# A shift table broadcast through diagonals and a matmul with ones, instead of transposes of a broadcast column

## What was changed

The column of -L is spread in another way. VectorE multiplies the identity with NL of a block's three heads, which gives three diagonals [128, 3 x 128] in one of two buffers `dg`. TensorE multiplies an all-ones matrix with them: one float32 matmul of 384 columns per block, into one of two banks. ACT copies each bank to NM, and VectorE copies none. Blocks 0 to 7 are handed out while `shifts(1)` waits for its Exp, 8 to 15 while it waits for its Ln, and 16 to 25 after it; with `SPARE[0]` empty nothing is handed out in `shifts(0)`.

```diff
--- before.py
+++ after.py
@@ -425,24 +425,16 @@
     L, NL, top, total = (T[k] for k in ("L", "NL", "top", "total"))
     with ExitStack() as ctx:
         sem = lambda name: T["sem"]("s_" + name)
+        dg = ctx.enter_context(nc.sbuf_tensor("b_dg", [P, 2, HEADS, P], F32))
         ps = ctx.enter_context(nc.psum_tensor("b_ps", [P, 8, BANK], F32))
-        s_dve, s_z, s_exp, s_u, s_sum, s_ln, s_lin, s_nl, s_bc, s_act, s_vec = map(
-            sem, ("dve", "z", "exp", "u", "sum", "ln", "lin", "diag", "bc", "bank", "corr"))
+        s_dve, s_z, s_exp, s_u, s_sum, s_ln, s_lin, s_diag, s_bc, s_bank = map(
+            sem, ("dve", "z", "exp", "u", "sum", "ln", "lin", "diag", "bc", "bank"))
         block = ctx.enter_context(nc.Block())
         bc3 = lambda x, n: x.unsqueeze(2).to_broadcast([P, n, BANDS])
         edge, mid = T["edges"][:, 0:BANDS + 1], T["edges"][:, BANDS + 1:2 * BANDS + 1]
         cube = lambda x, n: x[:, 0:n * BANDS].rearrange("p (n k) -> p n k", k=BANDS)
-        RINGED = [7, 0, 1, 2, 3]
-        spread = [(b, min(4, first + nb - b), h) for first, nb in HALVES for b in range(first, first + nb, 4)
-                  for h in range(HEADS)]
-        early = sum(1 for b, _, _ in spread if b < HALVES[0][1])
-        by_act = [q < early or q % 2 == 0 for q in range(len(spread))]
-
-        def given(engine, q, copy, s_own):
-
-            b, nb, h = spread[q]
-            engine.wait_ge(s_bc, q + 1)
-            copy(NM[:, h, b * P:(b + nb) * P], ps[:, RINGED[q % 5], 0:nb * P]).then_inc(s_own, 1)
+        PAIRS = [7, 0]
+        SPARE = [[range(0)] * 2, [range(0, 8), range(8, 16)]]
 
         @block.sync
         def _(sp):
@@ -470,7 +462,15 @@
                     step(v.tensor_tensor(flat, flat, U[:, :, k, :], ALU.subtract))
             m.then_inc(s_u, 1)
 
-            def shifts(g):
+            def diagonals(blocks):
+                for q in blocks:
+                    if q >= 2:
+                        v.wait_ge(s_bc, q - 1)
+                    v.tensor_tensor(dg[:, q % 2], T["eye"][:].unsqueeze(1).to_broadcast([P, HEADS, P]),
+                                    NL[:, HEADS * q:HEADS * (q + 1)].unsqueeze(2).to_broadcast([P, HEADS, P]),
+                                    ALU.mult).then_inc(s_diag, 1)
+
+            def shifts(g, spare):
 
                 first, nb = HALVES[g]
                 n = nb * HEADS
@@ -493,41 +493,40 @@
                 step(v.tensor_tensor(cube(y, n), mid.unsqueeze(1).to_broadcast([P, n, BANDS]), bc3(tg, n),
                                      ALU.subtract))
                 v.tensor_scalar(y, y, 80.0, None, ALU.min).then_inc(s_lin, 1)
+                diagonals(spare[0])
                 v.wait_ge(s_ln, 2 * g + 1)
                 step(v.tensor_tensor(y, y, S, ALU.mult))
                 step(v.tensor_reduce(sg, cube(y, n), AX, ALU.add))
                 v.tensor_scalar(sg, sg, 0.5, None, ALU.max).then_inc(s_lin, 1)
+                diagonals(spare[1])
                 v.wait_ge(s_ln, 2 * g + 2)
                 step(v.tensor_tensor(Lg, sg, tg, ALU.add))
-                v.tensor_scalar(NLg, Lg, -1.0, None, ALU.mult).then_inc(s_nl, 1)
-
-            shifts(0)
-            shifts(1)
-            for q in range(early, len(spread)):
-                if not by_act[q]:
-                    given(v, q, v.tensor_copy, s_vec)
-            v.wait_ge(s_nl, 2)
+                step(v.tensor_scalar(NLg, Lg, -1.0, None, ALU.mult))
+
+            shifts(0, SPARE[0])
+            shifts(1, SPARE[1])
+            diagonals(range(16, NB))
 
         @block.scalar
         def _(a):
             a.wait_ge(s_z, 1)
             a.activation(value, value, ACT.Exp).then_inc(s_exp, 1)
+            def spread_out(blocks):
+                for q in blocks:
+                    a.wait_ge(s_bc, q + 1)
+                    a.copy(NM[:, :, q * P:(q + 1) * P], ps[:, PAIRS[q % 2], 0:HEADS * P].rearrange(
+                        "p (h i) -> p h i", h=HEADS)).then_inc(s_bank, 1)
+
             for g, (first, nb) in enumerate(HALVES):
                 n = nb * HEADS
                 y, sg = value[:, 0:n * BANDS], total[:, first * HEADS:(first + nb) * HEADS]
-                if g:
-                    for q in range(0, early // 2):
-                        given(a, q, a.copy, s_act)
                 a.wait_ge(s_lin, 2 * g + 1)
                 a.activation(y, y, ACT.Exp).then_inc(s_ln, 1)
-                if g:
-                    for q in range(early // 2, 3 * early // 4):
-                        given(a, q, a.copy, s_act)
+                spread_out(SPARE[g][0])
                 a.wait_ge(s_lin, 2 * g + 2)
                 a.activation(sg, sg, ACT.Ln).then_inc(s_ln, 1)
-            for q in range(3 * early // 4, len(spread)):
-                if by_act[q]:
-                    given(a, q, a.copy, s_act)
+                spread_out(SPARE[g][1])
+            spread_out(range(16, NB))
 
         @block.tensor
         def _(pe):
@@ -540,20 +539,12 @@
                                       U[:, j].rearrange("p k c -> p (k c)"), start=(j == 0), stop=(j == NB - 1),
                                       skip_group_check=True)
                 m.then_inc(s_sum, 1)
-            for q, (b, nb, h) in enumerate(spread):
-                if q in (0, early):
-                    pe.wait_ge(s_nl, 1 if q == 0 else 2)
-                if q >= 5:
-                    used = sum(by_act[0:q - 4])
-                    if by_act[q - 5]:
-                        pe.wait_ge(s_act, used)
-                    else:
-                        pe.wait_ge(s_vec, q - 4 - used)
-                for i in range(nb):
-                    n = HEADS * (b + i) + h
-                    m = pe.transpose(ps[:, RINGED[q % 5], i * P:(i + 1) * P], NL[:, n:n + 1].to_broadcast([P, P]),
-                                     T["eye"][:])
-                m.then_inc(s_bc, 1)
+            for q in range(NB):
+                pe.wait_ge(s_diag, q + 1)
+                if q >= 2:
+                    pe.wait_ge(s_bank, q - 1)
+                pe.matmul(ps[:, PAIRS[q % 2], 0:HEADS * P], T["ones"][:],
+                          dg[:, q % 2].rearrange("p h i -> p (h i)"), start=True, stop=True).then_inc(s_bc, 1)
 
 
 def merged_program(nc, t, T, slots, ys):
```

## What the kernel has to compute

```python
def _gat_head(h, node_adj, edge_adj, W, a):
    hW = h @ W
    hp = (node_adj > 0).astype(hW.dtype) @ hW
    hm = (node_adj < 0).astype(hW.dtype) @ hW
    e_plus = jax.nn.leaky_relu(jnp.concatenate([hp, hm], axis=1) @ a, ALPHA)[:, 0]
    e_minus = jax.nn.leaky_relu(jnp.concatenate([hm, hp], axis=1) @ a, ALPHA)[:, 0]
    att = jnp.where(edge_adj > 0, e_plus[None, :], NEG_INF)
    att = jnp.where(edge_adj < 0, e_minus[None, :], att)
    att = jax.nn.softmax(att, axis=1)
    return att * edge_adj @ hW
```

## Baseline

| what | value |
|---|---|
| time, median of 3 runs | 1620.14 us (1619.73 to 1620.92) |
| the profiled execution | 1619.73 us, span of the core 1617.9 us |
| mean granted TensorE clock | 0.931 |
| busy: TensorE, VectorE, ACT | 1434.0, 1058.9, 653.4 us |
| mask matmuls of the bands (L539) | 262.02 to 296.1 us |
| transposes (L554) | 78, between 296.1 and 310.33 us |
| copies to NM (L445) | 17 on ACT, 4 on VectorE, 296.77 to 310.74 us |
| first read of NM (L591) | 311.06 us |

### Profiler output for the unedited kernel

The page is one execution under the profiler, slowest core; times in us unless marked ns, Lnnn a source line. Parts: engine busy times, 40 slices in busy tenths (PEclk is TensorE's granted clock), DMA queues, the critical chain, the costliest instruction groups (busy, mean ns, idle before and its releaser), DMA issues. The chain is left out here.

```text
span 1617.9 us, 23247 instructions
## 1 busy us (share of the span) xinstructions
PE 1434.0 (89%) x9656; PEld 711.8 (44%) x9656; DVE 1058.9 (65%) x1465; ACT 653.4 (40%) x576; POOL 101.0 (6%) x109
## 2 busy tenths in 40 slices
PE   4898996699999999999895688899999898889992
PEld 4343336544444444444343433333333333467772
DVE  5555652688888888887376957777676664035653
ACT  3000000576776776776255211343334434433330
POOL 0000000000000000000000000000000004500256
PEclk9899997899999999999897859999999999989996
DMA  4575740422322322310102153000000002111233
GB/s 162 184 247 188 238 149 2 175 84 100 111 85 94 117 85 92 119 43 1 45 0 102 30 135 113 1 2 1 2 2 2 1 1 64 39 53 53 71 87 101
DMA packets 58588, 128.70 MB, mean 80 GB/s; under 512 B 6853, under 2 KB 43757, under 8 KB 54765
## 3 DMA queue, kind: packets, MB, share of 16 engines
q1 hardware_dynamic: 55149, 120.31, 22.4%
q0 software_dynamic: 3328, 6.82, 1.4%
HBM read 109.52 MB, written 13.76 MB: 76 GB/s over the span
## 5 line engine op out<-in xcount | busy, mean ns | idle before, releaser
L655 PE MATMUL m_G<-room,m_hw 128*128 128x512 f32 (+1 forms) x1092 | 442.6, 565 | 6.3 <-DVE room L597 6.3
L655 PEld LDWEIGHTS m_G<-room,m_hw 128*128 128x128 f32 x1092 | 208.5, 191 | 242.4 <-issue 225.8
L1625 DVE TENSOR_REDUCE t_pm<-t_M 128x1 f32<-128x512 f32 (+3 forms) x392 | 232.9, 631 | 108.2 <-PE t_M L1477 71.8
L1585 ACT ACTIVATE t_pt<-t_S 128x2048 f32<-128x2048 f32 (+1 forms) x110 | 168.5, 1532 | 298.9 <-PE t_S L1530 182.4
L313 PE MATMUL a_ps<-a_at,H 128*128 128x512 f32 (+1 forms) x364 | 165.1, 596 | 10.9 <-DVE a_mm L263 10.9
L1477 PE MATMUL t_M<-KA,QA 96*32 96x512 bf16 (+3 forms) x1568 | 142.2, 387 | 32.7 <-DVE t_pm L1625 26.6
L597 DVE TENSOR_TENSOR room<-room 128x3328 f32<-128x3328 f32 x42 | 150.8, 3619 | 7.5 <-ACT room L625 4.8
L591 DVE TENSOR_SCALAR room<-NM,Ecol 128x3328 f32<-128x3328 f32 x52 | 101.6, 1953 | 64.6 <-PE m_G L655 64.2
L1477 PEld LDWEIGHTS t_M<-KA,QA 96*32 96x32 bf16 x1568 | 39.7, 97 | 172.1 <-DVE t_pm L1625 147.0
L1524 PE MATMUL t_S<-Q,K 32*128 32x512 f32 (+3 forms) x880 | 109.3, 567 | 3.0 <-ACT t_pt L1585 0.4
L313 PEld LDWEIGHTS a_ps<-a_at,H 128*128 128x128 f32 x364 | 67.6, 197 | 97.6 <-issue 81.2
(11 more groups left out here) (289 smaller groups left out, 1733.7 us busy)
## 6 DMA issues: line engine op xcount, KB each, us to landing
a_at<-in_adjT SPq DMA_DIRECT2D x26, 896.0 KB, 4.7
room<-in_adjT SPq DMA_DIRECT2D x14, 1664.0 KB, 6.6
a_at<-in_adjT SPq DMA_DIRECT2D x26, 768.0 KB, 4.3
XR<-in_adjT SPq DMA_DIRECT2D x6, 1664.0 KB, 7.1
H<-in_adjT SPq DMA_DIRECT2D x6, 1664.0 KB, 6.6
e_xt<-xtable SPq DMA_DIRECT2D x15, 256.0 KB, 3.0
ytable<-e_y SPq DMA_DIRECT2D x15, 256.0 KB, 2.4
q_cs<-in_rope SPq DMA_DIRECT2D x1, 3328.0 KB, 11.0
```

Source lines behind the costliest of these rows:

```text
L655: m = pe.matmul(G[:, k, 0:w], hw[:, b % 2, h * C:(h + 1) * C], ys[n % NY][:, c0:c0 + w], start=(n == 0), stop=(n == HEADS * NB - 1), skip_ ...
L1585: a.activation(pt[:, n % 2, :, col:w], S[:, :, col:w], ACT.Exp, scale=float(HD) ** -0.5).then_inc(s_e, 1)
L1625: v.tensor_reduce(pm[:, kc, h, s:s + 1], bank[:, 0:w], AX, ALU.max).then_inc(s_mr, 1)
```

## Measured

New time over old: 1.0089, so slower.

The kernel after takes 1633.62 us (median, 1632.81 to 1635.62), beside 1619.93 us of the kernel before in the same comparison: ratio 1.0089, 95% interval 1.0075 to 1.0104, so 14 us or 0.9% slower. The profiled execution took 1634.63 us, span 1632.8 us, mean granted clock 0.933.

What follows compares the result with a forecast made beforehand. The fill of NM, not the sum of all engines, was the bound: matmuls end near 301.8 + 19.2 + 4 = 325 against 310.3, 14.5 us later; less about 0.8, rounded to +13.5, 1633.6 us, 8 in 10 between 1627 and 1643.

Steps and rivals of the forecast that it cites:

- 0.8 us given back: Next stage: a projection matmul that ACT waits for runs at full clock, returning about 0.8 us.
- No block starts before the second half's shifts: Start of NM's fill: no block before VectorE's first diagonal, written after ACT's Exp starts at 301.18; first-half overlap lost.
- 0.74 us a block: Fill through two buffers and banks: two blocks need about 1.47 us with matmul, eviction and hand-over; 26 blocks 19.2 us.
- 2 us for a slow clock: Start of the fill, after TensorE's idle time: about three matmuls at the lower clock add 2 us.
- 2 us for the Ln: Between blocks 7 and 8 of the fill: ACT's Ln with its 1.28 us table load costs some 2 us.
- The way to no loss: Fill at 0.56 us a block ends near 318; warm TensorE saves some 4 us in merged stage: about 1623 us; same 0.04.

## Review

### Why the prediction was right, and where single terms were off

The forecast was 13.5 us slower, 1633.6 us; 13.7 us and 1633.62 were measured. Two terms missed in opposite directions, and the last steps were loose: 325 against 310.3 us is 14.7 us and was written as 14.5, and less the 0.8 us given back it was rounded down to 13.5. So the direction and the mechanism were forecast, and the closeness of the sum is partly luck.

**The cause.** The kernel after is slower because the fill of the table NM ends later. The next stage reads all of it, so the end of the fill moves the end of the kernel. The fill grew from 14.73 to 29.36 us, counted from the end of the mask matmuls to the first read of NM, the stretch of which the following speaks. Three things make these 14.6 us, taken one on top of the other. With only the start of the transposes moved behind the second half's shifts, the stretch grew by 4.8 us; this includes a slow clock at its start, behind a pause of TensorE of 7.5 us. With the new order, two banks and ACT as the only copying engine, but still with transposes, it had grown by 8.5 us, so these add 3.7. The diagonals with their float32 matmul add the last 6.2 us, the largest single part. The shares belong to this sequence; another sequence would divide them differently, and the 3.7 us weren't split further.

**No block starts before the second half's shifts.** The forecast put the first matmul 5.5 us behind the start of VectorE's second band reductions (301.8 against 296.33). It came 5.35 us behind (302.30 against 296.95). With four blocks handed out ahead, in a wait of VectorE, the stretch shrank by 3.5 us, 0.88 us a block: what isn't spread ahead is paid in full, as far as four blocks show it. That is more than the pace of 0.645 us, as the shorter pause also left the first block behind it at full clock (its copy came 0.95 us after its matmul's start instead of 1.68). That it is only 4.8 us in the old method has a reason that the forecast didn't have: three of ACT's copies had stood between its Exp and the table load for its Ln and had held up the second shifts, which took 8.78 us with them and 7.40 without. The forecast of the whole didn't use that, but an estimate of 6.5 us for the late start alone, made before that kernel ran, missed mainly by it.

**0.74 us a block.** Mis-sized a little: two blocks take 1.56 to 1.57 us at full clock, 0.78 each, as in the copies at 312.34 and 325.52. That a loop of two buffers sets the pace was right: with four buffers and banks it fell to 0.645 us and the stretch by 3.3 us. The forecast took one matmul at 0.81, its busy time. But the copy starts 0.95 us behind the start of its matmul (300.95 to 301.90 in a kernel whose TensorE was kept busy with extra matmuls up to the first block). With the copy's 0.48 and 0.13 until the next matmul starts (312.34 + 0.48 = 312.82, then 312.95) that makes 1.56 us for two blocks, as measured. The forecast also left out a second loop, that of the two diagonal buffers: 0.95, a diagonal of 0.56 and 0.05 until the matmul (301.69 + 0.56 = 302.25, then 302.30) make the same 1.56 us. From 312.9 us on the profile puts 15 of TensorE's 16 waits down to VectorE's diagonal and one to ACT's copy; with sums this close that doesn't tell which loop bound, and the run with four buffers widened both. The term was 26 x 0.04 = 1 us too small.

**2 us for a slow clock.** Right in size. The clock was 0.50 after a pause of 5.46 us, and the first copies were 1.27 to 1.29 us apart. With extra matmuls in the pause the clock stayed at 1.00 and the stretch fell by 1.83 us. The forecast counted about three slow matmuls, and three it was: the copies at 303.99, 305.26 and 306.55 follow slow ones, the one at 307.29 comes 0.74 us after. With four buffers and banks it was four (copies at 303.61, 304.89, 306.17 and 307.44 us). The Trainium skill, "TensorE: Matmul & The Clock Gate", Part 1: The HAM clock gate, says that how many matmuls run slow before the clock rises is no fixed number but hangs on their spacing. The traces agree: in the old method with only a late start, six banks, so 24 transposes, passed before the pace rose.

**2 us for the Ln.** Too large. From the copy of block 7 to that of block 10, 310.42 to 313.87, are 3.45 us, where three blocks at 0.78 take 2.34, so this place cost 1.1 us. The greater part of it isn't ACT's. Before the matmul of block 8, at 311.15, TensorE stood idle for 0.77 us, waiting for its diagonal: VectorE wrote it only behind three steps of the second half's shifts, which it did from 309.33 to 310.63. The copy of block 8 could have started at 312.10, 0.95 us behind its matmul's start, and started at 312.34 behind table load and Ln: those two cost some 0.24 us, as they ran while TensorE waited and then filled both banks. So the forecast charged 2 us to the Ln, where the traces show 0.8 us of VectorE's steps, which it had at nothing, and 0.2 us of the Ln. What was charged too much here, 0.9 us, cancels the 1 us of the pace.

**0.8 us given back.** The next stage's first projection took 0.91 us instead of 1.65, 0.74 us. Up to the second block's projection (343.50 us before, 358.00 after) the gain is 0.75 us in all. With extra matmuls in the pause, and with four buffers and banks, the first projection took 1.65 again, after waits of TensorE of 3.27 and 3.17 us beside 3.25 in the kernel after, so this gain hangs on when the clock falls.

**The way to no loss.** The strongest way to no loss that the forecast named needed VectorE's 0.56 us a block as the pace, and some 4 us gained by a warm TensorE in the next stage, where 0.75 came. It failed on TensorE: even with four buffers and banks, 26 matmuls of 384 float32 columns ran without a pause for 19.89 us, and the stretch stayed 11.3 us longer than before.

### What to carry to other kernels

A fill that stands whole in front of the next stage is judged by how much of it can run in waits that exist anyway: four blocks moved into an idle 2.6 us of VectorE took 3.5 us off the stretch. Where two engines pass buffers in a loop of two, add the time from the first engine's start to the second's, the second's own and the way back, halve the sum, and compare that with the slower engine alone: here (0.95 + 0.48 + 0.13) / 2 = 0.78 against 0.645 us. Do so for every loop on the way, and look for other work that an engine does between its passes: three steps of VectorE in front of one diagonal cost 0.8 us. In this kernel a column spread by transposes needs half of TensorE's time that a float32 matmul with ones needs, and none of VectorE's for the diagonal.

### What the runs showed of the hardware

A float32 transpose of 128 columns is cheaper than a float32 matmul of as many. At full clock four transposes fill a bank every 0.44 us (two banks between 311.83 and 312.71 in the old method with only a late start), 0.11 us each; the matmul takes 0.645 us for 384 columns, 0.215 for 128. At the lower clock it is 0.85 us for four transposes (303.99 to 304.84), 0.21 each, against 1.28 for 384 columns, 0.43 for 128. The ratio is two at both.

The clock rises with transposes alone. In that kernel TensorE had stood still for 7.5 us and then did nothing but float32 transposes; the windows, whose columns are window, length, busy time of TensorE, its weight loads, VectorE, ACT and GpSimd, granted clock, DMA share and GB/s:

```profile
306.00:308.00 2.00, 2.00 (x11) 2.00 (x10) 0.00 (x0) 1.45 (x3) 0.00 (x0) 0.50 0.00 0
308.00:310.00 2.00, 2.00 (x20) 2.00 (x19) 0.00 (x0) 1.74 (x4) 0.00 (x0) 0.93 0.00 0
310.00:312.00 2.00, 2.00 (x21) 2.00 (x20) 0.17 (x1) 2.00 (x5) 0.00 (x0) 1.00 0.00 0
```

The granted clock goes from 0.50 to 1.00, and the transposes in a window from 11 to 21. The Trainium skill, "TensorE: Matmul & The Clock Gate", Part 4: PE-mode transpose, says that the full clock "doesn't engage for transpose-mode". The two differ, and the measurement decides: for these float32 transposes, `pe.transpose` in the program, it does. The new order with transposes shows it again: 0.50 from 302 to 306 us, 1.00 from 308 on, with no other matmuls between.
